# A decoder layer's cross-attention on one NeuronCore: products with V one block behind the turns, other jobs in other slots

## Chip, core and metric
One NeuronCore of a Trainium2 chip runs the whole layer in one launch. The metric is the device time in microseconds (us). Engines: TensorE (PE, its weight loads PEld), VectorE (DVE), ScalarE (ACT), GpSimd (POOL) and SyncE (SP, which issues most DMAs).

## What is computed
A pre-norm decoder layer on x of 4 x 1024 x 256 in float32: a Mamba block, a cross-attention to 77 context rows with 16 heads of 16, and a mixture of 8 experts, each added to its input. The change is in the attention:

```python
q = (query @ Wq.T + bq).reshape(B, T, H, hd)
k = (key @ Wk.T + bk).reshape(B, M, H, hd)
v = (value @ Wv.T + bv).reshape(B, M, H, hd)
q = _apply_rope(q, query_position_ids)
scores = jnp.einsum('bthd,bmhd->bhtm', q, k) * scaling
attn = jax.nn.softmax(scores, axis=-1)
out = jnp.einsum('bhtm,bmhd->bthd', attn, v).reshape(B, T, D)
return out @ Wo.T + bo
```

with `query` the normalised x. The layer norm of the sum and the router's logits follow in the same stage.

## The kernel before
Three stages run one after the other, each ended by a barrier: Mamba (to about 917 us), attention, and dispatch with experts (from about 1275 us). `attention_phase` (line 608 on) cuts the 4096 tokens into 8 chunks c of 512. A chunk is 8 blocks, `g = 8 * c + q`: q from 0 to 3 is the first half of the heads, 4 to 7 the second, and a block does 128 tokens against 8 heads x 77 context rows. Every engine runs its own list, written out by the same loop over g from FIRST to LAST, and the lists meet through semaphores only; no engine takes its instructions out of order.

A block on each engine:
- TensorE: the scores of block g + 1 (L1097, into one of two pairs of PSUM banks); the turns, transposes of normalised probabilities, 128 columns a unit, five units a half, over all 512 tokens (L1108); the first job of the slot; the products of turned units with V (`times_v`, L1120), five of which add up in one PSUM bank to the half's output; then the other jobs.
- VectorE: `recip(g - 1)`, sum and reciprocal of the exponentials (L960, L964); `maxima(g + 1)` (L970); what it takes out of the jobs' bank; statistics and application of the two layer norms: at q7 it takes statistics of chunk c - 1's output (L943, L948, L950) and then applies the input norm for chunk c + 2 (`apply`, L955, t_xn), at q1 the output norm for chunk c - 2 (t_xn2s).
- ScalarE: at each half's second block the copy of the half's output (`head_out`, L857); eight exponentials (L842); the copies of turned units out of PSUM (L851, a ring of three tiles); copies of XT, QT and NT.
- GpSimd: `normalise(g - 1)`, the scaling of the exponentials by the reciprocal (L783); six steps of the rotation of the next chunk's q (`rope`, L801 to L806), each waiting for the one before; at q1 the output bias added to x (L821); at q0 of chunks 2 and 4 five products that mask V (L778).
- SyncE: stores a chunk of x2 when OUT1 is taken out, then a chunk of the normalised x2.

The jobs share one PSUM bank, and each waits until the one before has been taken out: XT (transposes of the normalised x), Q (projection of q, two parts), QT (transposes of the rotated q), OUT (output projection, two parts, added to x by VectorE), NT (transposes of the normalised output) and LG (router logits). XT, Q, QT are for chunk c + 1, OUT for c - 1, NT and LG for c - 2. `jobs_at` (L707) places them: XT0 and XT1 at q0, Q0 at q1, Q1 and NT0 at q2, NT1 at q3, LG at q4, OUT0 at q5, OUT1 and QT0 at q6, QT1 at q7. `units(g)` (L718) places the turns: unit 4 of the half before last at the first block of a half, units 0 and 1 at its second, 2 and 3 at the third and fourth. The products of a block are those of its turns. QT0 waits for all six rotation steps, XT for the four applications of q7, OUT for both halves' outputs, the first turn of a half for its four scalings. The products that make V itself (`values`) are spread over the eight blocks ahead of the first chunk, behind the jobs.

Of the kernel before, what the change touches and what calls it, by code (L numbers as in the profile page):

```python
# [607 lines left out]
def attention_phase(nc, x1, ctx_t, pos, wq, wk, wv, wo, bq, bk, bv, bo, ident_c, head_mask_c, v_mask_c, inv_freq_c, gate_w,  # L608
# [8 lines left out]
    TI = CH // P  # L617
# [17 lines left out]
    HALVES = 2 * NC  # L635
# [8 lines left out]
    with ExitStack() as ctx:  # L644
# [3 lines left out]
        def sem(name):  # L648
# [56 lines left out]
        LN, ROPE = 2 * TI + 1, 6  # L705

        jobs_at = [[("XT", 0, 1), ("XT", 1, 1)], [("Q", 0, 1)], [("Q", 1, 1), ("NT", 0, -2)], [("NT", 1, -2)],  # L707
                   [("LG", 0, -2)], [("OUT", 0, -1)], [("OUT", 1, -1), ("QT", 0, 1)], [("QT", 1, 1)]]

        def jobs(g):  # L710
            return [(kind, g // HT + ahead, i) for kind, i, ahead in jobs_at[g % HT] if 0 <= g // HT + ahead < NC]
# [6 lines left out]
        def units(g):  # L718
            half, at = g // TI, g % TI
            found = [(half - 2, 4)] if at == 0 else [(half - 1, 0), (half - 1, 1)] if at == 1 else [(half - 1, at)]  # L720
            return [(h, u) for h, u in found if 0 <= h < HALVES]

        VALUES_AT = [START + n * (HT - 1) // V_FILLS for n in range(V_FILLS)]
# [46 lines left out]
        @block.gpsimd  # L770
        def _(pool):
            tt = nc.gpsimd.tensor_tensor

            def mask_values(b):
                for u in range(UNITS):
                    pool.wait_ge(v_evac, (b * UNITS + u) // 2 + 1)
                    v = v_all[:, b, u, :].rearrange("p (a h d) -> p a h d", a=2, d=HD)
                    tt(v, v, v_mask[:, u, :].unsqueeze(1).unsqueeze(3).to_broadcast([P, 2, HP, HD]),  # L778
                       ALU.mult).then_inc(v_masked, 1)

            def normalise(g):
                pool.wait_ge(recip_done, g + 1)
                tt(probs_of(g), probs_of(g), rtotal[:, g % 2, :].unsqueeze(2).to_broadcast([P, HP, M]),  # L783
                   ALU.mult).then_inc(norm_done, 1)

            def half(t, n):
                return t[:].rearrange("p i (h d) -> p i h d", d=HD)[:, :, :, n * HD // 2:(n + 1) * HD // 2]

            def rope(c, k):
                def table(t):  # L790
                    return t[:, c * TI:(c + 1) * TI, :].unsqueeze(2).to_broadcast([P, TI, NH, HD // 2])

                if k == 0:
                    pool.wait_ge(sin_done, 2)
                    wait_emptied(pool, "Q", c, 1)
                    wait_emptied(pool, "Q", c, 0)
                if k:
                    pool.wait_ge(rope_step, ROPE * c + k)
                if k == 2 and c:
                    pool.wait_ge(qt_done, KD * c)  # L800
                ins = (lambda: tt(rope_a[:], half(q_in, 0), table(cos_t), ALU.mult),  # L801
                       lambda: tt(rope_b[:], half(q_in, 1), table(sin_t), ALU.mult),
                       lambda: tt(half(q_rot, 0), rope_a[:], rope_b[:], ALU.subtract),
                       lambda: tt(rope_a[:], half(q_in, 1), table(cos_t), ALU.mult),
                       lambda: tt(rope_b[:], half(q_in, 0), table(sin_t), ALU.mult),
                       lambda: tt(half(q_rot, 1), rope_a[:], rope_b[:], ALU.add))[k]()  # L806
                ins.then_inc(rope_step, 1)

            pool.wait_ge(consts, 16 * 9)
            for g in range(FIRST, LAST):  # L810
                c, q = g // HT, g % HT
                if g == -2:
                    mask_values(0)
                if 0 <= g - 1 < TOTAL:
                    normalise(g - 1)
                if 0 <= c + 1 < NC and q in (3, 4, 5):
                    for k in (2 * (q - 3), 2 * (q - 3) + 1):
                        rope(c + 1, k)
                if 0 <= c < NC and q == 1:
                    pool.wait_ge(xn_ready, TI * c + TI)  # L820
                    tt(xa[:, c, :, :], xa[:, c, :, :], bo_bc[:].unsqueeze(1).to_broadcast([P, TI, DM]),  # L821
                       ALU.add).then_inc(bo_added, 1)
                if q == 0 and c >= 0 and c % CB == 0 and c // CB + 1 < NBR:
                    mask_values(c // CB + 1)

        @block.scalar
        def _(act):
            a = nc.scalar
            def root(rstd, chain, log, c, ready):
                act.wait_ge(chain, LN * c + LN)  # L830
                a.activation(rstd[:], rstd[:], ACT.Ln).then_inc(log, 1)
                act.wait_ge(log, c + 1)
                a.activation(rstd[:], rstd[:], ACT.Exp, scale=-0.5).then_inc(ready, 1)

            def exps(g):
                act.wait_ge(max_done, g + 1)
                half = g // TI
                if half >= P_RING and g % TI == 0:
                    act.wait_ge(tr_done, UNITS * (half - P_RING) + UNITS)
                src, dst = scores_of(g), probs_of(g)  # L840
                for h in range(HP):
                    last = a.activation(dst[:, h, :], src[:, h // (HP // 2), h % (HP // 2), :], ACT.Exp,  # L842
                                        bias=nmax[:, g % 2, h:h + 1])
                last.then_inc(exp_done, 1)

            def turned(h, u):
                k, n = UNITS * h + u, ROWS[u]
                act.wait_ge(tr_done, k + 1)
                if k >= T_RING:
                    act.wait_ge(pv_done, k - T_RING + 1)  # L850
                a.activation(pT[0:n, k % T_RING, :], ps[0:n, T_BANK + k % 2, :], ACT.Copy).then_inc(tr_evac, 1)  # L851

            def head_out(h):
                act.wait_ge(pv_done, UNITS * h + UNITS)
                if h >= 4 and h % 2 == 0:
                    act.wait_ge(out_done, 2 * (h // 2 - 1))
                a.activation(oT[:, h // 2 % 2, h % 2, :], ps[:, O_BANK, :], ACT.Copy).then_inc(o_evac, 1)  # L857

            def keys_and_angles():
                act.wait_ge(k_consts, N_K)  # L860
                for c in range(KD):
                    act.wait_ge(k_done, c + 1)
                    a.activation(kT[:, c, :], ps[:, c, 0:NBR * M], ACT.Identity,
                                 bias=bk_col[:, c:c + 1]).then_inc(k_evac, 1)
                act.wait_ge(trig_step, 8)
                a.activation(sin_t[:], ang[:], ACT.Sin).then_inc(sin_done, 1)
                act.wait_ge(trig_step, 10)
                a.activation(cos_t[:], tmp_t[:], ACT.Sin).then_inc(sin_done, 1)
                a.preload_act_table_set(EXP_LN)

            a.preload_act_table_set(EXP_LN)
            for g in range(FIRST, LAST):
                c, q = g // HT, g % HT
                if g == START + 1:
                    keys_and_angles()
                if g % TI == 1 and 0 <= g // TI - 2 < HALVES:
                    head_out(g // TI - 2)
                if 0 <= g < TOTAL:
                    exps(g)
                for h, u in units(g):  # L880
                    turned(h, u)
                for kind, k, i in jobs(g):
                    if kind == "XT":
                        act.wait_ge(xt_done, KD * k + i + 1)
                        if i == 0 and k:
                            act.wait_ge(q_done, 2 * k)
                        a.activation(xnT[:, i, :], job_bank, ACT.Copy).then_inc(emptied, 1)
                    if kind == "QT":
                        act.wait_ge(qt_done, KD * k + i + 1)
                        if k >= 2:  # L890
                            act.wait_ge(s_done, HT * (k - 2) + HT)
                        a.activation(qT[:, k % 2, i, :], job_bank, ACT.Copy, scale=SCALE).then_inc(emptied, 1)  # L892
                    if kind == "NT":
                        act.wait_ge(nt_done, KD * k + i + 1)
                        if i == 0 and k:
                            act.wait_ge(lg_done, k)
                        a.activation(xn2T[:, i, :], job_bank, ACT.Copy).then_inc(emptied, 1)
                if q == 0 and 0 <= c - 2 < NC:
                    root(rstd2, ln2, log2, c - 2, rstd2_ready)
                if q == 6 and 0 <= c + 2 < NC:  # L900
                    root(rstd1, ln1, log1, c + 2, rstd1_ready)
# [126 lines left out]
        def _(pe):  # L1028
# [94 lines left out]
            for g in range(FIRST, LAST):  # L1123
# [9 lines left out]
                todo = jobs(g)  # L1133
                for kind, c, i in todo[:1]:
                    job(kind, c, i)
                for h, u in units(g):
                    times_v(h, u)
                for kind, c, i in todo[1:]:
                    job(kind, c, i)
# [527 lines left out]
```

## Time and profile before

| what | us |
|---|---|
| median of 3 runs (lowest, highest) | 2112.5 (2111.75, 2113.33) |
| the profiled execution | 2112.57 |
| its span in the trace | 2110.8 |
| attention stage: first load of x to the logits' copy | 917 to 1274.8 |
| TensorE busy over the span | 1893.8 (90%) |
| VectorE, ScalarE, GpSimd busy | 1172.5, 1087.4, 1044.1 |

All times are of one profiled execution, counted from its span's start. A row of the timeline gives start and length; in brackets stands how long the engine had stood idle and what it waited for. Lengths of matmuls overlap, so what a piece takes of TensorE is read from its start to the start of the next one.

### The profile page before, as it was taken

How to read it: one execution, taken by the hardware profiler on the slowest of the kernel's cores; microseconds unless marked ns; L12 is line 12 of the kernel's file. 1: busy time of each engine (PE TensorE's matmuls, PEld its weight loads, DVE VectorE, ACT ScalarE, POOL GpSimd, SP SyncE). 2: the span in 40 equal slices, each digit the busy share in tenths (PEclk: the TensorE clock that was granted, in tenths of full speed). 3: DMA queues.
4: the chain of work that ended last, by engine and by line, in shares of the span. 5: the costliest groups of instructions: out<-in, count | busy, mean ns of one | idle time of the engine just before them, and what ended most of it. 6: DMA issues, size and time to landing. Idle time of an engine off the chain costs nothing. (4 is left out here: it accounts for less than half of the span.)

```text
span 2110.8 us, 29062 instructions
## 1 busy us (share of the span) xinstructions
PE 1893.8 (90%) x10714; PEld 1536.7 (73%) x10714; DVE 1172.5 (56%) x1664; ACT 1087.4 (52%) x2119; POOL 1044.1 (49%) x712
## 2 busy tenths in 40 slices
PE   6889999999999998848999983799999999999998
PEld 2667777777777777736666653688888888888887
DVE  4889898989898988826666546311111111111111
ACT  3898989898989898715666650111111111111111
POOL 1687888788878787706646521222222222222121
PEclk8999999999999999969999995999999999999999
DMA  4021211111211111040000018444444444444441
GB/s 123 26 61 41 61 51 61 51 61 51 61 51 61 41 61 41 21 110 28 21 31 31 31 40 301 173 117 133 114 136 113 137 112 137 112 138 111 134 148 18
DMA packets 86637, 176.81 MB, mean 84 GB/s; under 512 B 12593, under 2 KB 57137, under 8 KB 76258
## 3 DMA queue, kind: packets, MB, share of 16 engines
q1 hardware_dynamic: 72834, 156.27, 21.6%
q0 software_dynamic: 13664, 18.69, 5.4%
q8 instruction: 87, 1.43, 0.3%
q14 instruction: 52, 0.43, 0.1%
HBM read 152.52 MB, written 22.41 MB: 83 GB/s over the span
## 5 line engine op out<-in xcount | busy, mean ns | idle before, releaser
L238 POOL TENSOR_TENSOR m_hc_ring<-m_h_ring,m_c_bc 128x1024 f32<-128x1024 f32 x256 | 605.8, 2372 | 122.4 <-DVE m_h_ring L399 104.1
L1559 PE MATMUL e_ps<-e_xT,w 128*128 128x256 f32 (+1 forms) x2560 | 503.1, 358 | 0.8 <-ACT e_xT L1486 0.8
L1559 PEld LDWEIGHTS e_ps<-e_xT,w 128*128 128x128 f32 x2560 | 443.0, 192 | 51.3 <-issue 1.1
L1470 POOL DMA_INDIRECT out<-e_y,ids x71 | 113.3, 1595 | 565.3 <-DVE e_y L1522 480.1
L490 PEld LDWEIGHTS m_ps<-m_ident,m_bxT 128*128 128x128 f32 x2048 | 234.6, 141 | 210.8 <-DVE m_h_ring L399 96.9
L283 ACT ACTIVATE m_a_ring<-m_delta,m_negA 128x512 f32<-128x512 f32 x512 | 366.3, 716 | 39.6 <-DVE m_h_ring L399 39.2
L490 PE MATMUL m_ps<-m_ident,m_bxT 128*128 128x128 f32 x2048 | 320.4, 279 | 61.9 <-DVE m_h_ring L399 55.9
L295 ACT ACTIVATE m_bxT<-m_uT,m_bT 128x512 f32<-128x512 f32 x512 | 364.7, 713 | 0.0
L1513 DVE TENSOR_TENSOR e_hT<-e_gact,e_ps 128x512 f32<-128x512 f32 x142 | 97.6, 687 | 447.4 <-ACT e_gact L1495 447.4
L399 DVE TENSOR_TENSOR_SCAN m_h_ring<-m_a_ring,m_carry,m_ps 128x512 f32<-128x512 f32 x256 | 316.2, 1265 | 27.5 <-ACT m_a_ring L283 13.5
L399 DVE TENSOR_TENSOR_SCAN m_h_ring<-m_a_ring,m_ps 128x512 f32<-128x512 f32 x256 | 303.6, 1207 | 35.8 <-ACT m_a_ring L283 12.4
L507 PE MATMUL m_ps<-m_ident,m_hc_ring 128*128 128x128 f32 x2048 | 307.7, 274 | 2.6 <-POOL m_hc_ring L238 1.7
L1495 ACT ACTIVATE e_gact<-e_ps 128x512 f32<-128x512 f32 x142 | 84.8, 597 | 416.6 <-PE e_ps L1559 416.6
L1573 PE MATMUL e_ps<-w,e_hT 128*128 x1136 | 251.8, 379 | 1.5 <-DVE e_hT L1513 1.5
L507 PEld LDWEIGHTS m_ps<-m_ident,m_hc_ring 128*128 128x128 f32 x2048 | 240.4, 141 | 4.8 <-DVE m_zT L444 2.6
L1573 PEld LDWEIGHTS e_ps<-w,e_hT 128*128 128x128 f32 x1136 | 215.1, 190 | 30.4 <-issue 1.7
L1486 ACT ACTIVATE e_xT<-e_ps 128x512 f32<-128x512 f32 (+1 forms) x40 | 21.9, 549 | 295.0 <-PE e_ps L1546 295.0
L1522 DVE TENSOR_SCALAR e_y<-e_ps,weights 128x256 f32<-128x256 f32 x71 | 31.5, 480 | 194.4 <-PE e_ps L1573 194.4
L783 POOL TENSOR_TENSOR t_probs<-t_probs,t_rtotal 128x616 f32<-128x616 f32 x64 | 77.8, 1216 | 123.0 <-DVE t_rtotal L964 122.9
L842 ACT ACTIVATE t_probs<-t_ps,t_nmax 128x77 f32<-128x77 f32 x512 | 118.8, 382 | 2.6 <-DVE t_nmax L970 2.6
L1120 PE MATMUL t_ps<-t_pT,t_v_all 128*128 128x512 f32 (+1 forms) x160 | 84.0, 623 | 13.6 <-ACT t_pT L851 13.2
L1097 PE MATMUL t_ps<-t_k_blk,t_qT 128*128 128x308 f32 x256 | 77.9, 427 | 6.9 <-ACT t_qT L892 4.1
(201 smaller groups left out, 2009.1 us busy)
## 6 DMA issues: line engine op xcount, KB each, us to landing
w<-in_gate_up_w SPq DMA_DIRECT2D x80, 1024.0 KB, 6.8
m_c_bc<-c_rows SPq DMA_DIRECT2D x32, 1024.0 KB, 5.9
w<-in_down_w SPq DMA_DIRECT2D x8, 1024.0 KB, 11.8
m_x_in<-in_x SPq DMA_DIRECT2D x8, 512.0 KB, 5.3
m_x_res<-in_x SPq DMA_DIRECT2D x8, 512.0 KB, 6.5
x<-m_x_res SPq DMA_DIRECT2D x8, 512.0 KB, 2.8
t_xa<-x SPq DMA_DIRECT2D x8, 512.0 KB, 4.0
out<-t_xa SPq DMA_DIRECT2D x8, 512.0 KB, 2.9
```

Of the source, the lines that this page charges most:

```text
L238: p.tensor_tensor(hc_ring[:, k % HC, :, :], h_ring[:, n % 2, e:e + 2, :], c_bc[:, n, :].unsqueeze(1).to_broadcast([P, 2, CT]), ALU.mult).t ...
L283: a.activation(a_ring[:, k % A_RING, :], delta[:, c % 2, e, :], ACT.Exp, scale=negA[:, e, n:n + 1]).then_inc(a_ready, 1)
L295: a.activation(bxT[:, row % BXT, i, :], uT[:, c % 2, i, :], ACT.Copy, scale=bT[:, c % 2, i, n:n + 1]).then_inc(bxT_ready, 1)
L399: v.tensor_tensor_scan(h_ring[:, n % 2, e, :], a_ring[:, k % A_RING, :], ps[:, BX + k % 2, :], initial, ALU.mult, ALU.add).then_inc(scan_d ...
L490: last = t.transpose(out[:, i * P:(i + 1) * P], src(i), ident[:])
L507: last = t.matmul(ps[:, Y + i, e * P:(e + 1) * P], hc_ring[:, k // 2 % HC, e % 2, i * P:(i + 1) * P], ident[:], is_transpose=True, start=( ...
L842: last = a.activation(dst[:, h, :], src[:, h // (HP // 2), h % (HP // 2), :], ACT.Exp, bias=nmax[:, g % 2, h:h + 1])
L1470: nc.gpsimd.indirect_dma_start(out=out, out_offset=bass.IndirectOffsetOnAxis(ap=ids[:, tile:tile + 1], axis=0), in_=y[:, s % 2, i, :], in_ ...
L1495: nc.scalar.activation(gact[:, k % 2, :], gu_bank(s, g, 0), ACT.Gelu).then_inc(g_ready, 1)
L1513: nc.vector.tensor_tensor(h_out(s, g), gact[:, k % 2, :].rearrange("p (f t) -> p f t", f=n), gu_bank(s, g, 1).rearrange("p (f t) -> p f t" ...
L1559: last = t.matmul(gu_bank(s, g, which)[:, f * wide:(f + 1) * wide], w1[:, s % W1_RING, c, lo:lo + P], xT[:, s % 2, c, 0:wide], start=(c == ...
L1573: last = t.matmul(ps[:, Y_BANK + s % 2, i * D:(i + 1) * D], hT[:, s % 2, f, i * P:(i + 1) * P], w2[:, bass.ds(e, 1), f, :].rearrange("p a ...
```

## The change
The products of a block are no longer those of its turns but those of the block before: unit 3 at a half's first block, 4 at the second, 0 and 1 at the third, 2 at the fourth (`products`). The copy of a half's output follows one block later on ScalarE. QT0 moves from q6 to q5, QT1 from q7 to q6, OUT0 from q5 to q6 and OUT1 from q6 to q7. GpSimd does the six rotation steps three at q3 and three at q4, where it did two at each of q3, q4 and q5. Sizes, buffers and instructions stay as they are.

```diff
         jobs_at = [[("XT", 0, 1), ("XT", 1, 1)], [("Q", 0, 1)], [("Q", 1, 1), ("NT", 0, -2)], [("NT", 1, -2)],
-                   [("LG", 0, -2)], [("OUT", 0, -1)], [("OUT", 1, -1), ("QT", 0, 1)], [("QT", 1, 1)]]
+                   [("LG", 0, -2)], [("QT", 0, 1)], [("OUT", 0, -1), ("QT", 1, 1)], [("OUT", 1, -1)]]
...
+        def products(g):
+            half, at = g // TI, g % TI
+            found = [(half - 2, 3)] if at == 0 else [(half - 2, 4)] if at == 1 else \
+                [(half - 1, 0), (half - 1, 1)] if at == 2 else [(half - 1, 2)]
+            return [(h, u) for h, u in found if 0 <= h < HALVES]
...
-                if 0 <= c + 1 < NC and q in (3, 4, 5):
-                    for k in (2 * (q - 3), 2 * (q - 3) + 1):
+                if 0 <= c + 1 < NC and q in (3, 4):
+                    for k in range(3 * (q - 3), 3 * (q - 3) + 3):
                         rope(c + 1, k)
...
-                if g % TI == 1 and 0 <= g // TI - 2 < HALVES:
+                if g % TI == 2 and 0 <= g // TI - 2 < HALVES:
                     head_out(g // TI - 2)
...
-                for h, u in units(g):
+                for h, u in products(g):
                     times_v(h, u)
```

## Rows read from the trace of the kernel before
**Rows 1.** Windows of chunks 2, 5 and 7: length, busy per engine (count), clock, DMA.
```profile
1029.47:1066.34 36.87, 34.30 (x166) 24.00 (x165) 24.36 (x57) 24.12 (x88) 22.30 (x20) 1.00 0.09 30
1139.75:1176.31 36.56, 34.23 (x166) 24.00 (x165) 22.58 (x57) 24.12 (x88) 19.45 (x15) 1.00 0.09 30
1212.75:1243.28 30.53, 27.67 (x130) 18.86 (x128) 18.68 (x41) 21.23 (x78) 11.96 (x9) 1.00 0.09 32
```
**Rows 2.** Waits of TensorE, 995 to 1243 us: in total, times, longest.
```profile
PE t_ps L1120 <- ACT t_pT L851: 11.8, 20, 1.0
PE t_ps L1097 <- ACT t_qT L892: 4.1, 6, 0.7
```
**Rows 3.** Timeline of TensorE, chunk 5, blocks q4 to q6: start, length, instruction.
```profile
1159.31 1.85 PE L1086 MATMUL t_ps<-t_gw,t_xn2T 128*128 128x8 f32 x16
1161.01 1.10 PE L1120 MATMUL t_ps<-t_pT,t_v_all 104*128 104x512 f32 x2
1161.95 1.20 PE L1097 MATMUL t_ps<-t_k_blk,t_qT 128*128 128x308 f32 x4
1162.99 1.04 PE L1108 MATMUL t_ps<-t_ident,t_probs 128*128 128x128 f32 x8
1163.87 1.89 PE L1060 MATMUL t_ps<-t_wo,t_oT 128*128 128x256 f32 x8
1165.60 1.88 PE L1120 MATMUL t_ps<-t_pT,t_v_all 128*128 128x512 f32 x4
1167.31 1.20 PE L1097 MATMUL t_ps<-t_k_blk,t_qT 128*128 128x308 f32 x4
```
**Rows 4.** Timeline of all engines, chunk 4, q6 and q7, to XT0 of q0.
```profile
1134.16 0.69 DVE L996 TENSOR_TENSOR t_xa<-t_ps,t_xa 128x512 f32<-128x512 f32 x1 [1.37 <-PE t_ps L1060]
1134.77 0.78 DVE L960 TENSOR_REDUCE t_total<-t_probs 128x8 f32<-128x616 f32 x1
...
1135.94 1.22 POOL L783 TENSOR_TENSOR t_probs<-t_probs,t_rtotal 128x616 f32<-128x616 f32 x1 [3.22 <-DVE t_rtotal L964]
...
1138.31 1.39 DVE L943 BATCH_NORM_STATS2 t_stats<-t_xa 128x6 f32<-128x256 f32 x4
...
1140.10 1.38 DVE L955 TENSOR_SCALAR t_xn<-t_xa,t_mv,t_rstd 128x256 f32<-128x256 f32 x4
...
1141.63 0.63 PE L1053 MATMUL t_ps<-t_ident,t_xn 128*128 128x128 f32 x4 [0.24 <-DVE t_xn L955]
```
**Rows 5.** Timeline of GpSimd, chunk 4, q3 and q4: scaling and rotation steps.
```profile
1117.80 1.22 POOL L783 TENSOR_TENSOR t_probs<-t_probs,t_rtotal 128x616 f32<-128x616 f32 x1 [1.09 <-DVE t_rtotal L964]
1118.98 1.26 POOL L801 TENSOR_TENSOR t_rope_a<-t_q,t_trig 128x512 f32<-128x512 f32 x1
1120.32 1.26 POOL L802 TENSOR_TENSOR t_rope_b<-t_q,t_trig 128x512 f32<-128x512 f32 x1
1121.54 1.21 POOL L783 TENSOR_TENSOR t_probs<-t_probs,t_rtotal 128x616 f32<-128x616 f32 x1
```
**Rows 6.** Timeline of GpSimd and VectorE, chunk 2, q0 and q1: masks, bias, application.
```profile
1033.46 2.94 POOL L778 TENSOR_TENSOR t_v_all<-t_v_all,t_v_mask 128x256 f32<-128x256 f32 x5
...
1037.53 2.35 POOL L821 TENSOR_TENSOR t_xa<-t_xa,t_bo 128x1024 f32<-128x1024 f32 x1
1037.65 3.35 DVE L955 TENSOR_SCALAR t_xn2s<-t_xa,t_mv,t_rstd 128x256 f32<-128x256 f32 x4
```
**Rows 7.** Timeline of GpSimd and TensorE, start and chunk 0; last a 2-us window (clock 0.51).
```profile
960.64 1.27 POOL L806 TENSOR_TENSOR t_q_rot<-t_rope_a,t_rope_b 128x512 f32<-128x512 f32 x1
...
963.17 0.60 PE L1053 MATMUL t_ps<-t_ident,t_q_rot 128*128 128x128 f32 x4
...
984.18 1.97 PE L1108 MATMUL t_ps<-t_ident,t_probs 128*128 128x128 f32 x8 [1.15 <-POOL t_probs L783]
...
984.00:986.00 2.00, 1.82 (x9) 1.59 (x9) 1.97 (x7) 0.62 (x2) 1.92 (x3) 0.51 0.00 0
```
**Rows 8.** Timeline of TensorE, end of the stage: last turns, and OUT0 of chunk 7.
```profile
1246.17 1.10 PE L1108 MATMUL t_ps<-t_ident,t_probs 128*128 128x128 f32 x8 [0.48 <-POOL t_probs L783]
...
1257.86 1.97 PE L1060 MATMUL t_ps<-t_wo,t_oT 128*128 128x256 f32 x8 [0.78 <-ACT t_oT L857]
```

## The prediction
> **What bounds the kernel now.** I read the page first: TensorE is busy 90% of the span, and the chain that ended last runs through TensorE alone in the experts' stage, which the change doesn't touch. So the question is what the attention stage, some 280 us, is worth. The windows by chunk come next [rows 1]: from chunk 2 on, a chunk of eight blocks takes 36.56 us (36.87 where GpSimd also masks values), chunk 7 takes 30.53, and TensorE is busy 34.2 of 36.56. The reader is to see that it is the fullest engine and still not full. The list of waits names one cause [rows 2]: the products with V stand 11.8 us, 20 times, for ScalarE's copy of the turned probabilities.
>
> The timeline of TensorE gives what each piece takes from its start to the next start [rows 3]: LG 1.70, a product 0.94, scores 1.04, two turns 0.88 (one, or any other four transposes: 0.44), OUT or Q 1.73, two products 1.71. Summed in the order of before, the blocks q5 to q4 are 5.36, 4.59, 2.86, 3.30, 5.36, 4.59, 2.86 and 4.12: 33.04 us. The chunk takes 36.56, so TensorE waits 3.5 us a chunk, the products' wait among it. That is all the change can win there, some 3 us in each of five full chunks.
>
> **The change part by part.** Nothing is added or removed; TensorE does the same 33.04 us. The new order gives, for q0 to q7: 3.30, 4.59, 5.36, 2.86, 4.12, 3.30, 5.36, 4.15. The products run a block after their turns, so ScalarE's copies have a whole block of cover and that wait goes. The wait for QT0's copy ahead of the scores at q7 goes too, since QT0 now stands two blocks ahead. The ring of three turned tiles holds: a copy waits for the product three units back, which has run at least a block before. The output of a half leaves PSUM at q2 and q6, just ahead of its first reader, as at q1 and q5 before; I price it at nothing, because between the last product and OUT0 lie scores and a turn (1.48 us), and where nothing lies between, at the very end, OUT0 waits 0.78 [rows 8]. If that cover were gone it would cost that 0.78 a chunk. SyncE's store of x2 waits for OUT1, a block later; the store of xn2 queued behind it isn't due before q1. What is late next are two things that were hidden.
>
> *OUT1 at q7.* VectorE is in order, and in q7 it now has OUT1's addition ahead of the statistics and of the normalised x that XT0 needs at q0. OUT1 starts at q7 + 1.48 and takes 1.89 to its end [rows 3], so its addition starts at 3.41; 0.61 later the statistics, 1.79 later the application, 1.53 after its start XT0 [rows 4]: q7 + 7.34. TensorE gets there at 4.15 + 1.48 = 5.63. **XT0 waits 1.71 us**, in the five passages into chunks 2 to 6 (0.24 in the row of before). Behind the waiting XT0 stand a product, XT1 and all later scores.
>
> *The rotation in two blocks.* Q1 (q2) is added in at q2 + 3.41; VectorE then starts the sum of q2 at 4.02 and GpSimd scales 1.17 later [rows 4], at 5.19. On GpSimd a scaling takes 1.18 to the next start, a rotation step 1.34, a scaling behind a step 1.22 [rows 5]. So: steps at 6.37, 7.71, 9.05; scaling at 10.27; steps at 11.45, 12.79, 14.13, done 1.26 later at 15.39; QT0 can go at 15.5. TensorE is there at 5.36 + 2.86 + 4.12 + 1.92 = 14.26. **QT0 waits 1.25 us**, and product 4 behind it. Before, QT0 came a block later and behind OUT1.
>
> A plain chunk: 33.04 + 1.71 + 1.25 = 36.0, 0.56 less than before. In chunks 2 and 4 GpSimd puts five mask products (2.94) between two scalings. After the late application of q7 the sum of q7 starts at q0 + 2.95, so scaling, masks, scaling and bias addition (2.35) start at 4.12, 5.30, 8.2 and 9.37 and end at 11.72, which is q1 + 6.7. The row shows VectorE's application, started beside that addition, lasting 3.35 in place of 1.38 and ending 1.12 after it [rows 6, 4]; now it would end at q1 + 7.8, Q1's addition would be 1.5 late, NT0 would wait 0.7 and QT0 0.75 more: 33.04 + 1.71 + 0.7 + 2.0 = 37.45, against 36.87. Chunks 2 to 6: 2 x 37.45 + 3 x 36.0 = 182.9 against 1212.75 - 1029.47 = 183.3 [rows 1]: **-0.4 us**.
>
> *Start.* The rotation for chunk 0 ends at 961.91, and QT0 stood behind the values until 963.17 [rows 7]. Now a value product (1.73) stands behind QT0: its predecessors end at 961.44, QT0 waits to 962.0 (0.56), and QT1 (0.44) comes ahead of the first scores: +1.0. In chunk 0 the scaling that the first turns wait for (984.18) stands behind one more step: 984.18 + 1.0 + 1.34 = 986.5. Three steps later, 990.5, QT0; next block 991.04; then 3.63 and 2.42 (no OUT yet), 3.30, 4.59: chunk 1's q2 at 1004.98. There, without NT and LG, TensorE would reach QT0 after 11.7 us and the rotation takes 15.5: a wait of 3.8. QT0, product, q6, q7: 1004.98 + 15.5 + 0.49 + 0.94 + 5.36 + 4.15 = 1031.4, against 1029.47 [rows 1]: **+2.0 us**, the start's 1.0 included.
>
> *End.* Chunk 7 has no XT, Q or QT: its blocks are 2.42, 2.86, 3.63, 2.86, 4.12, 2.86, 4.92 and 3.11, 26.8 us. The scaling of q7, behind OUT1 and the statistics, ends at q0 + 4.05, so the turns wait 0.6; the bias addition behind the next scaling runs from q0 + 5.8 to 8.1 and the application, held by it, ends at 9.2, where NT0 could go at 7.4: 1.9. So 29.3 against 30.53. Then the last turns: the last sum stands behind OUT1 and the statistics too, 4.77 after the start of block 63, and its scaling ends at 7.16, so the turns start 4.05 after block 64 instead of 1246.17 - 1243.28 = 2.9. From them to OUT0 it was 11.69 [rows 8]; with turns and products overlapped, 11.2. Together -1.2 + 1.2 - 0.5 = **-0.5 us**.
>
> On that bias addition a rule could decide otherwise. The Trainium skill, "SBUF — State Buffer", section "SBUF: two separate sides", says that VectorE and GpSimd share a pair of ports that whoever starts first holds for its whole instruction. Were VectorE first in chunk 7, the addition would be held and NT0's 1.9 us would go and the sum below be 2112.7; in rows 6 the addition had started first, so no row shows the other order.
>
> *Clock.* After the wait ahead of 984.18 the granted clock was 0.51, half, for 2 us, and eight transposes took 1.97 instead of 1.04 [rows 7, 3]. There the turns now end some 1.9 after 986.5, and QT0 stands until 990.5, a second wait of 2.1 us, which may hold the clock down. Bounds: 0, or once more the 3.63 of that block; I take 1.0, the nearest row's loss.
>
> Sum: +2.0 - 0.4 - 0.5 + 1.0 = +2.1. On the profiled execution's own 2112.57 us (span 2110.8 and 1.8 around it; the median is 2112.5): **2114.6 us**, no change that a measurement can tell: 0.2%, or 4.2 us, is about what it tells.
>
> **The rivals.** *The rotation is in time* (faster). If GpSimd gets the third sum earlier than I put it, QT0 waits for nothing: 3 x 1.25 + 2 x 2.0 in chunks 2 to 6, 3.8 in chunk 1, 2.1 in chunk 0: 2114.6 - 13.7 = 2101. It decides if the sixth step ends before q2 + 14.2. For it: GpSimd is idle for more than a third of a chunk. Against: the sum stands behind Q1's addition in VectorE's order, and the steps depend on one another at 1.34 each.
>
> *The clock falls in the new waits* (slower). For it: the row of 0.51. That fall cost 0.9 on the turns [rows 7, 3]; with as much again on what came behind them, an estimate, one costs 1.8. The waits of 2 us and more are those of chunks 0, 1, 2, 4 and of the last turns; with a fall at the four that I haven't counted, 4 x 1.8 = 7.2: 2122. It decides from a wait somewhere between 1.0, which in chunks 2 to 6 left the clock at 1.00 [rows 1, 2], and the stretch ahead of 984.18. The Trainium skill, "TensorE: Matmul & The Clock Gate", Part 1, has half clock as the default that activity lifts, which speaks for this rival.
>
> *The change doesn't do what it says*: the products would still wait if ScalarE's copies came more than a block late. The 11.8 us would stay under the new waits: about 2126. But the longest of those waits is 1.0 [rows 2], and the shortest block of a full chunk 2.86, so hardly.
>
> **How the numbers follow.** Forecast 0.58, rotation in time 0.15, clock 0.22, products still waiting 0.05. The forecast's own range is 2109 to 2117: each of the two waits is known to 0.3 us in five chunks, the clock's bounds add -1.0 and +2.6. The range 2104 to 2122 takes in most of the neighbouring cases. Faster is the first rival's 0.15; slower the last one's 0.05 and 0.20 of the clock's 0.22, of which a single fall (0.02) stays inside 0.2%; so same is 0.58 + 0.02.
>
> **What would show it.** The products' wait for ScalarE near zero; XT0 waiting some 1.7 us for VectorE's normalised x at each q0, and QT0 some 1.25 (2 in chunks 2 and 4, 3.8 in chunk 1) for the last rotation step; plain chunks of 36.0 us, chunk 2 starting near 1031.4; the last turns later after block 64. I'm wrong if QT0 or XT0 show no wait (then far faster), or if the granted clock of chunks 1 to 6 leaves 1.00.

## The result and the profile after

The changed kernel takes **2121.6 us** (median of 5 runs, 2120.9 to 2122.6) where the kernel before, in 5 runs, takes 2112.5: a ratio of 1.0044 [1.0033, 1.0055], slower by some 9 us. Measured once more in another comparison it was 2118.8 against 2112.3, a ratio of 1.0029 [1.0019, 1.0040]. The forecast was 2114.6, no change; the time lies inside the range, at the place of the clock rival (2122).

The profiled execution took 2120.9 us, with a span of 2119.1. What the change does lies in the attention stage. From its first transposes of x to the last logits it went from 336.6 to 347.95 us, 11.3 more; what comes ahead was 3.0 us shorter, and the rest took 839.7 in both. (Code ahead and behind is the same in all kernels here, and their profiles still put the first transposes anywhere from 930.6 to 934.9 and the rest between 836.7 and 840.8. Below, the stage is therefore given beside the time.)

Line numbers of the kernel after are six higher than before. The windows of chunks 2, 3, 4 and 7, with the columns of [rows 1]: window, length, busy time of PE, PEld, DVE, ACT and POOL (count), granted clock, DMA share and GB/s.

```profile
1032.10:1071.36 39.26, 34.92 (x166) 25.12 (x165) 24.55 (x56) 24.30 (x88) 22.30 (x20) 0.96 0.08 28
1071.36:1107.37 36.01, 33.01 (x165) 24.06 (x164) 23.24 (x56) 24.18 (x88) 19.45 (x15) 1.00 0.09 30
1107.37:1146.61 39.24, 34.92 (x166) 25.12 (x164) 24.50 (x56) 24.29 (x88) 22.29 (x20) 0.96 0.08 27
1218.63:1247.69 29.06, 26.75 (x129) 18.62 (x128) 19.71 (x40) 20.85 (x76) 12.11 (x9) 1.00 0.11 37
```

Two things are to be seen. A plain chunk is shorter than before, 36.01 against 36.56, and so is chunk 7. The chunks in which GpSimd masks values (2 and 4) are 2.4 us longer than before, and of these four windows they alone show a mean clock under 1.00: TensorE does the same work there in 34.92 busy us where a plain chunk has 33.01.

What TensorE waited for from 995 to 1247 us, like [rows 2] to the end of chunk 7 (total, times, longest):

```profile
PE t_ps L1059 <- POOL t_q_rot L812: 10.5, 6, 2.9
PE t_ps L1059 <- DVE t_xn L961: 8.8, 5, 1.8
PE t_ps L1114 <- POOL t_probs L789: 1.5, 2, 0.8
PE t_ps L1059 <- DVE t_xn2s L961: 1.5, 1, 1.5
PE t_ps L1059 <- DVE t_q L996: 1.3, 2, 0.6
```

The products' wait for ScalarE (11.8 us, 20 times) and the scores' for QT are gone from the list. In their place QT0 waits for the rotation (L812) and XT0 for VectorE's application (L961), fewer times, but each time longer: nothing in [rows 2] is over 1.0.

What such a wait does next, in the timeline of TensorE in chunk 2, from the turns of q5 on (start, length, instruction, idle time and its cause):

```profile
1055.96 1.04 PE L1114 MATMUL t_ps<-t_ident,t_probs 128*128 128x128 f32 x8
1058.93 0.63 PE L1059 MATMUL t_ps<-t_ident,t_q_rot 128*128 128x128 f32 x4 [1.93 <-POOL t_q_rot L812]
1059.39 1.02 PE L1126 MATMUL t_ps<-t_pT,t_v_all 104*128 104x512 f32 x2
1060.25 2.05 PE L1103 MATMUL t_ps<-t_k_blk,t_qT 128*128 128x308 f32 x4
1062.10 1.06 PE L1114 MATMUL t_ps<-t_ident,t_probs 128*128 128x128 f32 x4
1062.95 2.35 PE L1066 MATMUL t_ps<-t_wo,t_oT 128*128 128x256 f32 x8
1065.14 1.88 PE L1126 MATMUL t_ps<-t_pT,t_v_all 128*128 128x512 f32 x4
```

QT0 and the product behind the wait run as ever; then scores take 2.05 for 1.20, a turn 1.06 for 0.60 and OUT0 2.35 for 1.89. Chunk 4 shows the same (scores 2.21). The granted clock says why. Windows of 2 us, columns as above; clock third from the end:

```profile
1058.00:1060.00 2.00, 1.07 (x6) 0.86 (x7) 0.36 (x2) 0.41 (x1) 2.00 (x3) 1.00 0.01 4
1060.00:1062.00 2.00, 2.00 (x5) 1.11 (x5) 0.00 (x0) 1.74 (x8) 1.13 (x1) 0.61 0.00 0
1062.00:1064.00 2.00, 2.00 (x8) 1.72 (x7) 0.80 (x1) 1.37 (x5) 0.00 (x0) 0.53 0.00 0
1064.00:1066.00 2.00, 2.00 (x10) 1.37 (x9) 0.66 (x2) 0.00 (x0) 0.00 (x0) 1.00 0.00 0
...
986.00:988.00 2.00, 0.07 (x1) 0.00 (x0) 0.00 (x0) 0.60 (x1) 1.92 (x3) 0.50 0.00 0
988.00:990.00 2.00, 1.92 (x7) 1.60 (x8) 0.00 (x0) 0.79 (x3) 2.00 (x2) 0.50 0.00 0
990.00:992.00 2.00, 2.00 (x8) 1.54 (x7) 0.74 (x2) 1.53 (x8) 0.29 (x1) 0.50 0.00 0
...
1020.00:1022.00 2.00, 2.00 (x6) 1.41 (x7) 0.00 (x0) 0.60 (x1) 2.00 (x2) 0.50 0.00 0
...
1252.00:1254.00 2.00, 1.88 (x9) 1.88 (x10) 0.86 (x3) 0.60 (x1) 0.07 (x1) 0.50 0.10 33
1254.00:1256.00 2.00, 2.00 (x5) 0.85 (x5) 0.00 (x0) 0.77 (x2) 0.00 (x0) 0.50 0.67 229
1256.00:1258.00 2.00, 2.00 (x9) 1.63 (x8) 0.00 (x0) 1.49 (x3) 0.00 (x0) 0.50 0.00 0
```

After 1060 TensorE runs for some 3.5 us at 0.50, the lower of its two levels (1.2 of 2.4 GHz). Such a drop is called a fall below. The other windows stand at the waits of chunks 0 and 1 and at the last turns. These places in the timeline, answering [rows 7] and [rows 8]:

```profile
984.10 1.97 PE L1114 MATMUL t_ps<-t_ident,t_probs 128*128 128x128 f32 x8 [2.49 <-POOL t_probs L789]
988.08 1.09 PE L1059 MATMUL t_ps<-t_ident,t_q_rot 128*128 128x128 f32 x4 [2.02 <-POOL t_q_rot L812]
988.97 2.26 PE L1103 MATMUL t_ps<-t_k_blk,t_qT 128*128 128x308 f32 x4
...
1019.86 1.08 PE L1059 MATMUL t_ps<-t_ident,t_q_rot 128*128 128x128 f32 x4 [2.90 <-POOL t_q_rot L812]
1020.74 1.91 PE L1126 MATMUL t_ps<-t_pT,t_v_all 104*128 104x512 f32 x2
...
1252.12 1.97 PE L1114 MATMUL t_ps<-t_ident,t_probs 128*128 128x128 f32 x8 [2.97 <-POOL t_probs L789]
...
1266.20 1.96 PE L1066 MATMUL t_ps<-t_wo,t_oT 128*128 128x256 f32 x8 [0.78 <-ACT t_oT L863]
```

Each wait of 2 us and more is followed by half clock. In chunk 0 the wait ahead of QT0 didn't bring the clock down, it found it down: the window 986 to 988, in which TensorE stands idle, is at 0.50 already, behind the turns' wait of 2.49, and the clock is up again only after 992. From the last turns to OUT0 it is 14.08 us, against 11.69 before.

### The profile page after: what moved, and what is told of

The parts are those of the page before. It is cut to its first block and busy times, and to the rows that moved or that the text cites. A ratio compares the mean times of both kernels' runs of the same rounds, so it can differ in the third digit from the quotient of the medians.

```text
span 2119.1 us, 29062 instructions
## 1 busy us (share of the span) xinstructions
PE 1891.8 (89%) x10714; PEld 1541.5 (73%) x10714; DVE 1174.9 (55%) x1664; ACT 1088.5 (51%) x2119; POOL 1044.8 (49%) x712
## 5 line engine op out<-in xcount | busy, mean ns | idle before, releaser
L976 DVE TENSOR_REDUCE t_nmax<-t_ps 128x8 f32<-128x616 f32 x64 | 50.8, 793 | 56.5 <-PE t_ps L1103 55.8
## 6 DMA issues: line engine op xcount, KB each, us to landing
w<-in_down_w SPq DMA_DIRECT2D x8, 1024.0 KB, 11.8
```

## Experiments

Two theories stood against each other. **The clock**: the schedule came out as forecast, and what is lost on top is TensorE at half clock after its new long waits. **The order alone**: the new waits themselves cost the 9 us (VectorE with no slack, the rotation too late), and the clock comes along. Table of all runs; "to OUT0" is from the start of chunk 6 to OUT0 of chunk 7, "stage" from the first transposes to the last logits.

| kernel | median us | ratio to before | chunk 2 | chunk 3 | to OUT0 | stage |
|---|---|---|---|---|---|---|
| before | 2112.0 to 2112.5 | 1 | 36.87 | 36.55 | 81.55 | 336.6 |
| after | 2121.6 | 1.0044 [1.0033, 1.0055] | 39.26 | 36.01 | 83.58 | 347.95 |
| after_again | 2118.8 | 1.0029 [1.0019, 1.0040] | 39.24 | 36.02 | 83.57 | 348.0 |
| e1_warm | 2112.5 | 1.0006 [0.9996, 1.0015] | 37.48 | 35.97 | 82.13 | 341.1 |
| e7_warm_at_xt | 2121.6 | 1.0045 [1.0032, 1.0058] | 37.56 | 35.94 | 83.30 | 349.3 |
| e2_apply_first | 2113.8 | 1.0000 [0.9990, 1.0010] | 35.98 | 34.13 | 80.40 | 339.8 |
| e3_rope_first | 2108.3 | 0.9982 [0.9973, 0.9992] | 36.62 | 35.06 | 79.69 | 335.4 |
| e4_qt_at_q6 | 2097.3 | 0.9925 [0.9912, 0.9939] | 35.02 | 34.17 | 79.75 | 324.65 |
| e5_qt6_apply | 2098.5 | 0.9931 [0.9918, 0.9943] | 34.91 | 34.41 | 79.19 | 324.8 |
| e6_qt6_apply_stats | 2095.4 | 0.9921 [0.9907, 0.9935] | 34.75 | 34.40 | 76.54 | 322.7 |
| e8_qt1_first | 2089.8 | 0.9898 [0.9883, 0.9913] | 33.25 | 32.86 | 76.55 | 316.6 |

**e1_warm**: the change, with work put into the wait, so that TensorE stands idle for less of it.

```diff
+                if kind == "QT" and i == 0:
+                    for j in range(8):
+                        t.transpose(job_bank[:, j % TI * P:(j % TI + 1) * P], ident[:], ident[:])
                 if kind == "QT":
                     pe.wait_ge(rope_step, ROPE * c + ROPE)
```

> The changed kernel with eight transposes more ahead of QT0, written to the jobs' bank that QT0 overwrites: they keep TensorE at work for 0.88 us of the wait for the rotation (1.24 us in plain chunks, 1.93 in chunks 2 and 4, 2.9 in chunk 1) and compute nothing that is used. Theory (the loss is the clock falling behind the longer waits): scores of q6 in chunks 2 and 4 take 1.04 us again instead of some 2, those chunks 37.5 us instead of 39.25, and the kernel some 3 to 5 us less than the changed one, 2117 to 2118.5. Rival (the waits themselves are the loss, the clock is a by-product): chunks 2 and 4 stay at 39.2 and the time is that of the changed kernel or 0.5 us above it, 2121.5 to 2122.

More work, less time: 9.1 us less than after in the medians (6.3 less than after_again), 6.8 us less in the profiled stage, where 3 to 5 had been expected. In chunk 2 (timeline of TensorE, from the turns of q5):

```profile
1055.33 1.04 PE L1117 MATMUL t_ps<-t_ident,t_probs 128*128 128x128 f32 x8
1056.20 1.04 PE L1081 MATMUL t_ps<-t_ident 128*128 128x128 f32 x8
1058.19 0.66 PE L1059 MATMUL t_ps<-t_ident,t_q_rot 128*128 128x128 f32 x4 [0.95 <-POOL t_q_rot L812]
1058.68 1.02 PE L1129 MATMUL t_ps<-t_pT,t_v_all 104*128 104x512 f32 x2
1059.55 1.20 PE L1106 MATMUL t_ps<-t_k_blk,t_qT 128*128 128x308 f32 x4
```

From the turns to QT0 it is 2.86 us here and 2.97 in the kernel after: the rotation comes hardly earlier. But 1.93 of idle time have become 0.95, the scores take 1.20, and no scores of chunks 1, 2 and 4 are slow any more (those of chunk 0 still are, 2.26). Chunk 2 takes 37.48, the forecast's 37.45 for a mask chunk. The stage's 6.8 us are 1.5 in chunk 1, 1.8 in each mask chunk, 0.2 in chunk 0 and 1.5 at the end. Those at the end aren't the transposes' doing: no QT stands there, and the last turns wait 2.97 in both kernels. So with the delay left as it is, the idle time alone is worth at least 1.5 us a fall; this the rival cannot give. In chunk 1 QT0 still stands idle for 1.94 us here, and no fall follows.

**e7_warm_at_xt**, the control: the same eight transposes, ahead of XT0's wait (1.76 us, after which no fall was seen) in place of QT0's.

```diff
+                if kind == "XT" and i == 0:
+                    for j in range(8):
+                        t.transpose(job_bank[:, j % TI * P:(j % TI + 1) * P], ident[:], ident[:])
```

> The changed kernel with eight transposes more ahead of XT0 (0.88 us), inside the wait of 1.76 us for the normalised x, behind which the trace of the changed kernel shows no slow matmuls; ahead of QT0 nothing is added. A control for the transposes ahead of QT0. Theory (they helped there only because the clock fell there): chunks of 36.0 and 39.25 us as in the changed kernel, and its time within 1.5 us, 2120 to 2123. Rival (filling any wait helps, by something else than the clock): some 5 us or more below the changed kernel.

No gain: 2121.6, against 2118.8 for the changed kernel beside it. The filling only shortens XT0's idle time to 0.80, and the long waits at QT0 stand. One thing was not expected: the fall in chunk 2 is missing, after the same wait, and chunk 1 has a fuller one (scores at 1028.27), so that chunks 1 and 2 together take 75.04 against 74.84. Timeline of TensorE, QT0 of chunk 1 with its next scores, then of chunk 2:

```profile
1025.68 1.08 PE L1059 MATMUL t_ps<-t_ident,t_q_rot 128*128 128x128 f32 x4 [2.89 <-POOL t_q_rot L812]
...
1028.27 2.26 PE L1106 MATMUL t_ps<-t_k_blk,t_qT 128*128 128x308 f32 x4
...
1065.82 0.63 PE L1059 MATMUL t_ps<-t_ident,t_q_rot 128*128 128x128 f32 x4 [1.92 <-POOL t_q_rot L812]
...
1067.14 1.20 PE L1106 MATMUL t_ps<-t_k_blk,t_qT 128*128 128x308 f32 x4
```

**after_again** is the changed kernel once more, beside e7:

> The changed kernel once more, beside the others on this chip: some 9 us above the kernel of before, 2121.

Its median is 2.8 us below the first. Its chunks agree with the first profile to 0.02 us, falls included. In the two profiled executions, then, the stage repeats. Where the 2.8 us come from they don't show.

**e2_apply_first** takes VectorE's part of the delay away: at q7 the application for XT0 runs ahead of OUT1's addition and the statistics.

```diff
+                if q == 7 and 0 <= c + 2 < NC:
+                    if c + 2:
+                        dve.wait_ge(xt_done, KD * (c + 2))
+                    apply(c + 2, xn, mv1, rstd1, rstd1_ready, xn_ready)
                 for kind, k, i in jobs(g):
...
-                    if q == 7:
-                        if c + 2:
-                            dve.wait_ge(xt_done, KD * (c + 2))
-                        apply(c + 2, xn, mv1, rstd1, rstd1_ready, xn_ready)
```

> The changed kernel with the normalised x for XT0 applied at q7 ahead of OUT1's addition on VectorE, not behind it and the statistics. Theory (VectorE's order makes XT0's wait, but VectorE has no slack to give): XT0's 1.76 us go in five passages, and the sums behind come as late as before, so bias addition, application and Q1's addition move 1 to 1.7 us against TensorE: QT0 and NT0 wait that much longer, and the kernel gains 2 to 3 us only, about 2119. Rival (the wait is a matter of order alone): the whole 8.8 us come back, about 2113.

I had expected most of the gain to come back as other waits on VectorE. It didn't: XT0's wait is gone, a plain chunk is 1.88 shorter, and the stage 8.1. QT0's waits are unchanged, 1.24, 1.93 and 2.90. Chunk 0 is 1.9 longer than in after (33.59 for 31.68), with scores of 2.05 behind XT waits of 1.24 and 0.69 that are the same in both. In chunk 4 the clock falls after 1.92 as in the kernel after, in chunk 2 it doesn't after 1.93; first the QT0 and scores of chunk 2, then of chunk 4, from the timeline of TensorE:

```profile
1063.28 0.63 PE L1059 MATMUL t_ps<-t_ident,t_q_rot 128*128 128x128 f32 x4 [1.93 <-POOL t_q_rot L812]
...
1064.61 1.20 PE L1103 MATMUL t_ps<-t_k_blk,t_qT 128*128 128x308 f32 x4
...
1133.40 0.63 PE L1059 MATMUL t_ps<-t_ident,t_q_rot 128*128 128x128 f32 x4 [1.92 <-POOL t_q_rot L812]
...
1134.73 2.20 PE L1103 MATMUL t_ps<-t_k_blk,t_qT 128*128 128x308 f32 x4
```

Within one kernel the two mask chunks, alike otherwise, take 35.98 and 37.67: the price of one fall, 1.7 us.

**e3_rope_first** takes GpSimd's part away: the first three rotation steps ahead of the scaling of q3.

```diff
+                if 0 <= c + 1 < NC and q == 3:
+                    for k in range(3):
+                        rope(c + 1, k)
                 if 0 <= g - 1 < TOTAL:
                     normalise(g - 1)
-                if 0 <= c + 1 < NC and q in (3, 4):
-                    for k in range(3 * (q - 3), 3 * (q - 3) + 3):
+                if 0 <= c + 1 < NC and q == 4:
+                    for k in range(3, 6):
                         rope(c + 1, k)
```

> The changed kernel with GpSimd's first three rotation steps of q3 ahead of the scaling of that block, not behind it. Theory (the chain of scaling and six steps makes QT0's wait, and the clock falls only behind the longer waits): QT0's wait falls to some 0.35 us in plain chunks and 1.0 in chunks 2 and 4, where the clock stays up; 3 x 0.9 + 2 x (0.9 + 1.7) + 2 in chunks 0 and 1, some 10 us less, about 2112. Rival (the clock falls whatever the wait): 6 to 7 us less, about 2115. Rival (the scalings are late instead): the turns of q5 wait for the fourth scaling and the time is that of the changed kernel.

2108.3, 4 us below what I wrote down. QT0's waits are 0.28 in plain chunks and 0.99 in mask chunks, and there is no fall there; the 2.90 in chunk 1 stays, with a fall behind it. The end of the stage (timeline of TensorE, last turns and OUT0) is worth a look:

```profile
1242.60 1.09 PE L1117 MATMUL t_ps<-t_ident,t_probs 128*128 128x128 f32 x8 [2.97 <-POOL t_probs L789]
...
1253.74 1.97 PE L1069 MATMUL t_ps<-t_wo,t_oT 128*128 128x256 f32 x8 [0.78 <-ACT t_oT L866]
```

The wait is the same 2.97 as in the kernel after, but the clock stays at 1.00 from 1242 to 1250, and from turns to OUT0 it is 11.14 us: what was forecast for after (11.2), where 14.08 was measured. So those 2.9 us are the clock's, and a wait of 2.97 doesn't always make it fall.

**e4_qt_at_q6** keeps the products one block behind and gives the rotation its block back: QT at q6 and q7, ahead of and behind OUT.

```diff
-                   [("LG", 0, -2)], [("QT", 0, 1)], [("OUT", 0, -1), ("QT", 1, 1)], [("OUT", 1, -1)]]
+                   [("LG", 0, -2)], [], [("QT", 0, 1), ("OUT", 0, -1)], [("OUT", 1, -1), ("QT", 1, 1)]]
```

> The changed kernel with QT0 as the first job of q6 and QT1 as the second of q7, OUT0 as the second of q6; products one block behind and rotation as in the change. So the lag of the products is tried with the rotation's full cover. Theory: QT0 waits for nothing, the clock stays up in chunks 1 to 6, XT0 still waits 1.7 us: plain chunks 34.8 us, chunks 2 and 4 about 35.5, chunks 0 and 1 some 6 us less; some 18 us less than the changed kernel, about 2103, faster than the kernel of before. Rival (the lag itself loses, by the late copies of the output or the sums behind OUT1): less than half of it, 2113 or more.

2097.3: faster than before by 15 us, 24 below after, and 6 more than expected. Of QT0, QT1 and XT0 (timeline of TensorE, chunk 2) only XT0 still waits, and less; QT1 now stands ahead of it:

```profile
1050.96 0.60 PE L1059 MATMUL t_ps<-t_ident,t_q_rot 128*128 128x128 f32 x4
...
1059.01 0.66 PE L1059 MATMUL t_ps<-t_ident,t_q_rot 128*128 128x128 f32 x4
...
1062.32 0.63 PE L1059 MATMUL t_ps<-t_ident,t_xn 128*128 128x128 f32 x4 [1.18 <-DVE t_xn L961]
```

A plain chunk loses QT0's 1.24 and 0.58 of XT0's wait: 36.01 - 1.82 = 34.19, measured 34.17. The lag of the products, with what goes along with it here (OUT a block later, the rotation in two blocks), is thus a gain; what made the change a loss is QT0's new place, with the waits there and the falls behind them. No run has the lag alone.

**e5_qt6_apply** is e4 with e2's edit on top, **e6_qt6_apply_stats** moves the statistics of the output norm from q7 to q0 of the next chunk as well, behind sum and maxima:

```diff
-                if q == 7 and 0 <= c - 1 < NC:
-                    wait_emptied(dve, "OUT", c - 1, 1)
+                if q == 0 and 0 <= c - 2 < NC:
+                    wait_emptied(dve, "OUT", c - 2, 1)
                     for i in range(TI):
-                        measure(c - 1, i, stats2, ln2)
-                    spread(c - 1, stats2, mv2, rstd2, ln2)
+                        measure(c - 2, i, stats2, ln2)
+                    spread(c - 2, stats2, mv2, rstd2, ln2)
```

> The kernel with QT0 at q6 (products one block behind, rotation in time) and, besides, the normalised x for XT0 applied ahead of OUT1's addition. Theory: XT0's remaining 1.18 us in five passages go and nothing takes their place, plain chunks 33.05 us, which is the sum of TensorE's own pieces; 5 to 6 us less than with QT0 at q6 alone, about 2091.5. Rival (VectorE is the next bound): plain chunks stay above 33.8 and less than 3 us are gained.

> As the one before, and the statistics of the output norm moved on VectorE from q7, ahead of the sum of q7, to q0, behind the sum and the maxima. Theory: the last sum of a half no longer stands behind OUT1 and the statistics, so the turns at the end of the stage wait less than 3 us and their clock stays up, and masks and bias addition of chunks 2 and 4 come earlier: 2 to 5 us less than without it, about 2088. Rival (ScalarE's root of the variance at q0 waits for the later statistics and holds the exponentials): 0 to 3 us more than without it.

e5 gains nothing over e4; my 5 to 6 us fell. XT0's wait of 1.18 went, and the jobs' shared bank brought two others. In its timeline of TensorE QT1, behind OUT1, waits until VectorE has taken OUT1 out, and XT1 for ScalarE's copy of XT0:

```profile
1164.76 0.66 PE L1059 MATMUL t_ps<-t_ident,t_q_rot 128*128 128x128 f32 x4 [0.75 <-DVE t_xa L1006]
...
1168.81 0.66 PE L1059 MATMUL t_ps<-t_ident,t_xn 128*128 128x128 f32 x4 [0.62 <-ACT t_xnT L893]
```

0.75 + 0.62 against 1.18: a plain chunk takes 34.41 for 34.17. e6 leaves the chunks as they are and shortens the end by 2.65 us (79.19 to 76.54), within the 2 to 5 expected, since the last sum no longer stands behind statistics: the last turns wait 0.93 in place of 2.97 and take 1.09, not 1.72.

**e8_qt1_first** is e6 with QT1 ahead of OUT1 at q7, so that behind OUT1 scores and a turn lie ahead of the next job in the bank, not one product alone:

```diff
-                   [("LG", 0, -2)], [], [("QT", 0, 1), ("OUT", 0, -1)], [("OUT", 1, -1), ("QT", 1, 1)]]
+                   [("LG", 0, -2)], [], [("QT", 0, 1), ("OUT", 0, -1)], [("QT", 1, 1), ("OUT", 1, -1)]]
```

> As the one with the statistics at q0, and QT1 as the first job of q7 with OUT1 as the second. There QT1 stood behind OUT1 in the jobs' bank and waited 0.75 us for OUT1's addition, which the earlier application had pushed back, and ScalarE's copy of QT1 held the exponentials of q0 and with them the copy that XT1 waits 0.62 us for. Theory: both waits go, plain chunks 33.1 to 33.3 us, the sum of TensorE's own pieces, five or six times 1.2 us less: about 2088.5. Rival (OUT1's addition now comes too late for the bank, and XT0 waits for it instead): 34 us and more, no gain.

2089.8 us, about 22 below before and 32 below after. Both waits are gone from the plain chunks. Its window of chunk 3 (columns as above):

```profile
1058.48:1091.34 32.86, 32.86 (x165) 23.99 (x164) 23.63 (x56) 24.26 (x87) 19.45 (x15) 1.00 0.10 33
```

TensorE is busy for the whole of it. The pieces of [rows 3] add up to 33.04; in the plain chunks nothing is left to win by order alone, and chunk 2 is within 0.4 us of them.

## Why the prediction was right in its waits and wrong in the clock

**The products' wait** (step: it goes): right, 11.8 us to none. So was the rest of the list: nobody waits for the later copy of a half's output but the very last OUT0, with its 0.78 as before.

**XT0 behind OUT1** (1.71): 1.76 five times. **QT0 behind the rotation** (1.25 plain, 2.0 with masks): 1.23 to 1.24 and 1.93; NT0 there 0.64 for 0.7. **A plain chunk** (36.0): 36.01. Walking each engine's list from start to start gave these to 0.1 us.

**Start and chunks 0 and 1** (+2.0): the schedule was right, the size not. From the first transposes to chunk 2 it was 100.65 us for 95.04, +5.6. QT0 waited 2.02 in chunk 0 (2.1 forecast), and in chunk 1 0.76 at the turns and 2.90 at QT0, 3.66 together (3.8). What is above +2.0 lies, as far as it can be counted, at half clock: behind 988.08 QT0 takes 0.89 to the next start for 0.44, scores 2.05 for 1.04, a turn 0.85 for 0.44, QT1 0.60 for 0.44, 2.0 us; in chunk 1 QT0, a product and scores another 1.4 (0.88 for 0.44, 1.71 for 0.94, 1.27 for 1.04). 2.0 + 3.4 = 5.4. (The kernel before lost some 0.8 of this kind in chunk 0 too: behind its slow turns two products, at 985.99, took 2.53 for 1.71. The forecast's schedule had let that go. Against the kernel before, the clock's loss is smaller by as much.)

**Mask chunks** (37.45): 39.26 and 39.24, 1.8 over, each with one fall. e1, with the delay left and the idle time filled, has 37.48.

**Chunk 7** (29.3): 29.06. Its NT0 waits 1.53 for the forecast's 1.9. The prediction's other case, VectorE first and no wait, is not settled by the rows of the timeline alone (GpSimd's scaling, VectorE's application, GpSimd's bias addition):

```profile
1223.38 1.22 POOL L789 TENSOR_TENSOR t_probs<-t_probs,t_rtotal 128x616 f32<-128x616 f32 x1 [0.49 <-DVE t_rtotal L970]
1223.91 3.85 DVE L961 TENSOR_SCALAR t_xn2s<-t_xa,t_mv,t_rstd 128x256 f32<-128x256 f32 x4
1224.55 2.41 POOL L827 TENSOR_TENSOR t_xa<-t_xa,t_bo 128x1024 f32<-128x1024 f32 x1
```

The application's row starts 0.64 ahead of the addition and still takes 3.85 for 1.38, the addition 2.41 for 2.35. But a row is four instructions. The first ran beside the scaling; the second started 0.11 behind the addition and took 2.45, to 0.15 behind the addition's end; the last two took 0.40 each. So at the instruction that counts GpSimd was first again, as in rows 6, and the prediction's rule (the Trainium skill, "SBUF — State Buffer", "SBUF: two separate sides"), which speaks of single instructions, agrees. Ahead of the last scaling VectorE was first (application from 1250.58, scaling from 1250.73), and the scaling took 1.34 for 1.22.

**Last turns** (4.05 after block 64): 4.43, since the last sum came 0.1 later than forecast, its scaling ran 1.34 for 1.22 and block 63 was 0.1 shorter. **Turns to OUT0** (11.2): 14.08 with the clock at 0.50 over 1252 to 1258, and 11.14 in e3 without the fall.

**The clock** (+1.0, bounds 0 and 3.63) is the step that failed. It counted one wait, that of chunk 0, at 1.0 us, and put the four others at nothing by leaving them to a rival. Measured: 3.4 in chunks 0 and 1, 3.6 in the mask chunks, 2.9 at the end, together **9.9 us** for 1.0. By the prediction's own sign of being wrong (the granted clock of chunks 1 to 6 leaves 1.00) it was wrong. The stage then adds up: forecast +2.1, clock 8.9 more, last turns 0.4 later, chunk 7 and the rest -0.1: 11.3, as measured. The profiled execution shows 3 us less because it reached the stage that much sooner.

That the time lies inside the range is no credit to the forecast: the range was drawn out to the clock rival's 2122. And that the rival comes within 0.4 us of the median is partly luck: by its sum the stage would have been 9.3 us longer (2.1 + 7.2), it was 11.3, and in the profiled execution the 3.0 us ahead of the stage hide the difference.

The chance went wrong with it. The forecast itself had put five waits of about 2 us and more into the schedule and read from [rows 7] that a wait of 1.15 in chunk 0 had ended at 0.51; the rival said what follows, four more falls at 1.8, 2122. Seen from the result, that row deserved more than a chance of 0.22. The rival's price of 1.8 was an estimate, and it held in full chunks: 1.8 in both mask chunks, 1.7 between e2's two, 1.4 in chunk 1; at the end it was 2.9. **The other rivals**: the rotation was not in time, but e4, which gives it a block more, shows what that is worth, 24 us below after; the forecast's 13.7 left out the falls that go with the waits, and e4 also takes 0.58 off each of XT0's waits.

## What to carry to other kernels

When an edit trades many short waits of the fullest engine for few long ones, price the clock behind each long wait, not the wait alone: here twenty waits of up to 1.0 cost 11.8 us and no clock, and five of 1.9 to 3.0 were followed by slow work that cost 9.9 us beyond the waits. Moving a consumer ahead of its producer's cover can undo a good reordering; try the parts one by one, since the lag of the products, with QT left at q6 and q7, was worth 15 us. Where a wait can't be moved, work that nobody needs may fill it: eight transposes ahead of QT0 gave back 5.4 us in chunks 0 to 5, where they stand.

## What the runs showed of the hardware

The clock doesn't follow the length of one wait alone. In chunks 2 to 6 no fall came behind XT0's 1.76 us (five times in each of four profiles: after, after_again, e1, e3); 1.92 to 1.93 was followed by a fall in both mask chunks of the kernel after, twice, and in one of two chunks in e2 and in e7; 2.9 in chunk 1 by one in each of the five profiles that have it, where e1's 1.94 was followed by none. The last turns waited 2.97 (2.96 in e4) in eight profiles: they ran at half clock from the start in after, after_again, e2 and e7 (1.97 for 1.09), in part in e4 and e5 (1.49 and 1.72), at full speed in e1, where only the products behind them were slow (1.78 for 1.02), and in e3, where no fall came up to 1250. In chunk 0, where TensorE waits often, e2 has a fall behind waits of 1.24 and 0.69 and the kernel after, with the same waits, has none there. What stood ahead seems to matter as well, since e7's chunk 2 kept its clock after a fuller fall in chunk 1; no run here isolates that, and it stays open. In the kernel after, half clock lasted some 3.5 us in chunk 2, over 6 at the end, and in chunk 0, where two waits of over 2 us came one behind the other, past 990.

VectorE's and GpSimd's orders, which I had taken for full, gave way at little loss: with the application ahead of OUT1's addition at q7, chunk 3 was shorter by 1.88 us, more than XT0's whole wait (e2, whose chunk 0 got 1.9 longer by a fall), and with the rotation ahead of a scaling by 0.95, the 0.96 that QT0's wait lost (e3). The next bound came from the one PSUM bank that the jobs share (e5), and it went by order alone (e8).
